# Output tiles of an attention loaded beside its last head, and transposes of integers moved behind the next projection

**Profiler page.** How to read it: one execution, slowest core, us unless ns; L and a number is a source line. 1 busy time by engine, 2 the same in 40 slices (tenths; PEclk the granted TensorE clock), 3 DMA queues, 4 the chain that set the end, 5 groups by cost and what they waited for, 6 DMA issues and landing times.

```text
span 3392.1 us, 63904 instructions; the slowest of 8 cores (3372.5 to 3392.1 us)
## 1 busy us (share of the span) xinstructions
PE 2994.9 (88%) x22000; PEld 1712.0 (50%) x22000; DVE 1509.9 (45%) x3148; ACT 2045.0 (60%) x2573; POOL 667.3 (20%) x729
## 2 busy tenths in 40 slices
PE   5899999999887899698999999998767999999995
PEld 3565666566553444355655655655333444444442
DVE  7532322333533777544444444433353444454543
ACT  4466666667684566366666666679344465555745
POOL 3312211211202444321121121120121010020202
PEclk9999999999998999899999999999898999999998
DMA  7200100100333333143343343235564011020202
GB/s 225 62 26 18 37 23 14 31 23 22 94 78 121 117 125 119 52 120 89 97 119 86 86 105 89 67 93 168 188 217 162 1 51 50 1 100 1 100 1 87
DMA packets 170275, 276.95 MB, mean 82 GB/s; under 512 B 25456, under 2 KB 107504, under 8 KB 169968
## 3 DMA queue, kind: packets, MB, share of 16 engines
q1 hardware_dynamic: 169968, 272.85, 27.2%
HBM read 191.00 MB, written 81.79 MB: 80 GB/s over the span
## 4 chain that ended last, share of the span: by engine, by line
PE 62%; DVE 12%; ACT 11%; issue 9%; DMA 4%; POOL 1%; SPq 1%; DVEq 0%; ACTq 0%; POOLq 0%
PE ps L686 61%; ACT junk L426 3%; ACT pf L1141 3%; DMA ao<-ao 2%; ACT yS L1239 1%; DMA rst<-woutT 1%; DVE kT L1455 1%; ACT yS L1265 1%; DVE x L1573 1%; DVE x L1620 1%; POOL xn L1748 1%; ACT qTt L1202 1%; DVE wb L1483 1%; DVE wf L1488 1%; DVE st_am L1585 1%
## 5 line engine op out<-in xcount | busy, mean ns | idle before, releaser
L1141 ACT ACTIVATE pf<-ps,negM 128x1024 bf16<-128x1024 f32 x896 | 984.2, 1115 | 436.4 <-PE ps L686 429.7
L686 PE MATMUL ps<-qT,kT 128*128 128x512 bf16 (+3 forms) x2304 | 647.8, 363 | 38.2 <-ACT pf L1141 20.3
L686 PE MATMUL ps<-xnT,wqk 128*128 128x512 bf16 x2048 | 596.1, 381 | 44.3 <-DVE kT L1455 18.5
L686 PE MATMUL ps<-v,pf 128*128 128x129 bf16 x7168 | 555.3, 220 | 1.4 <-ACT pf L1141 0.8
L686 PEld LDWEIGHTS ps<-v,pf 128*128 128x128 bf16 x7168 | 474.5, 97 | 157.8 <-issue 11.5
L686 PE MATMUL ps<-hT,W 128*128 128x512 bf16 x1536 | 355.3, 381 | 6.9 <-ACT yS L1265 5.5
L686 PE MATMUL ps<-wout,ao 128*128 128x512 bf16 x1024 | 258.3, 411 | 70.3 <-DMA ao<-ao 54.6
L686 PE MATMUL ps<-wv,xnT 128*128 128x256 bf16 x2048 | 281.8, 275 | 18.4 <-DVE kq L1431 6.4
L686 PEld LDWEIGHTS ps<-xnT,wqk 128*128 128x128 bf16 x2048 | 179.9, 97 | 233.3 <-issue 107.1
L1265 ACT ACTIVATE yS<-ps,bcol 128x512 bf16<-128x512 f32 x192 | 130.1, 679 | 250.1 <-PE ps L686 250.1
L686 PEld LDWEIGHTS ps<-qT,kT 128*128 128x128 bf16 x2304 | 195.2, 97 | 161.1 <-issue 78.0
(11 more groups left out here) (172 smaller groups left out, 3594.1 us busy)
## 6 DMA issues: line engine op xcount, KB each, us to landing
xr<-x SPq DMA_DIRECT2D x64, 512.0 KB, 3.0
qw<-qwT SPq DMA_DIRECT2D x48, 512.0 KB, 5.4
sc<-scT SPq DMA_DIRECT2D x384, 64.0 KB, 3.9
stage<-wqkvT SPq DMA_DIRECT2D x40, 512.0 KB, 4.9
xp<-x SPq DMA_DIRECT2D x32, 512.0 KB, 6.0
ao<-ot SPq DMA_DIRECT2D x128, 128.0 KB, 1.9
ao<-ao SPq DMA_DIRECT2D x32, 512.0 KB, 6.0
x<-x SPq DMA_DIRECT2D x32, 512.0 KB, 4.5
```

The lines of the kernel that those rows point to most:

```text
L686: return e.matmul(out, lhs, rhs, start=start, stop=stop, skip_group_check=True)
L1141: e.activation(M.pf[f % RF][:], M.pair(b), AF.Exp, bias=bias, scale=SCALE)._wait_ge(S.sm, n + 1).then_inc(S.ex)
```

**Starting point.**

| what | before |
|---|---|
| time, median of 3 runs | 3396.8 us |
| time of the profiled execution | 3393.6 us |
| its span, slowest core | 3392.1 us |
| TensorE matmul busy | 2994.9 us (88%) |
| ScalarE busy | 2045.0 us (60%) |
| VectorE busy | 1509.9 us (45%) |
| GpSimd busy | 667.3 us (20%) |
| mean granted TensorE clock, slowest core | 0.973 of full speed |

**Computes.**

```
def attn(x):      # 8 heads of 128, causal
    xn = x / max(norm(x), 1e-12) * sqrt(1024) * gamma
    q, k, v = split(xn @ w_qkv.T)
    out = softmax(causal(q * 128**-0.5 @ k.T)) @ v
    return out @ w_out.T
def ffn0(lhs):    # integers of 8 bits
    lhs_scale, rhs_scale = absmax over a row of lhs, a column of rhs, / 127
    q_lhs, q_rhs = clip(round(lhs / lhs_scale)), clip(round(rhs / rhs_scale))
    return (q_lhs @ q_rhs) * lhs_scale * rhs_scale
def ffn1(h):      # three blocks: linear, layernorm, gelu, linear, + h
    ...           # weights of 4 bits with scales, and a low-rank part

x = x + ln(attn(ln(x)))          # layer 0
x = x + ln(ffn0(ln(x)))
x = x + ln(attn(ln(x)))          # layer 1
x = x + ln(ffn1(ln(x)))
```

**Patch.** The first tiles of an attention's output (two pairs in layer 0, four in layer 1) get buffers of their own, in the space of keys and queries that the last head doesn't use, and are loaded at slots 16, 17, 24 and 25 of the last head. The next two pairs are loaded at the start of the projection's stage into the two old buffers. In layer 1 the residual's first two tiles are loaded at slots 40 and 44 as well, and some buffers change places to make room. The output weights are centred at slot 6 of eight instead of 4. Between the layers, the transposes of the quantised integers and ScalarE's copies of them move from the end of a round to behind the next round's first projection, and `dve_spread` moves behind the first product. In the first stage, the first pair's roots and coefficients are computed one round earlier, and the first units of weights one round later.

```diff
--- before.py
+++ after.py
@@ -24,6 +24,8 @@
 MAGIC = 12582912.0
 EPS = 1e-5
 LAG = 4
+
+AHEAD = (2, 4)
 RF = 8
 NSLOT = 72 * H
 
@@ -287,16 +289,16 @@
         self.z = [P(f"z{i}", [128, 1024], F32, "WK", 16384 + 4096 * i) for i in range(2)]
         self.c = [P(f"c{i}", [128, 1024], F32, "WK", 24576 + 4096 * i) for i in range(2)]
         self.ao = [P(f"ao{i}", [128, 8, 256], BF16, "WK", 32768 + 4096 * i) for i in range(2)]
+        self.aoq = [P(f"aoq{i}", [128, 8, 256], BF16, "KQ", 4096 * i) for i in range(4)]
         self.rsb = P("rsb", [128, 1024], F32, "WK", 40960)
         self.qb = [P("qb0", [128, 1024], BF16, "WK", 45056), P("qb1", [128, 1024], BF16, "X", 2048)]
         self.qTt = [P(f"qTt{i}", [128, 8, 128], BF16, "WK", FO + 16384 + 2048 * i) for i in range(2)]
         self.xn = [P(f"xn{i}", [128, 1024], BF16, "WK", FO + 20480 + 2048 * i) for i in range(2)]
 
-        self.x3 = [P(f"x3_{i}", [128, 1024], F32, "WK", 16384 + 4096 * i if i < 4 else FO + 4096 * i)
-                   for i in range(5)]
+        self.x3 = [P(f"x3_{i}", [128, 1024], F32, "WK", at) for i, at in enumerate((24576, 28672, 16384, 20480, FO + 16384))]
         self.W = [P(f"W{i}", [128, 8, 1024], BF16, *(("XN", 16384 * i) if i < 4 else ("V", 16384 * (i - 4))))
                   for i in range(6)]
-        at = [("KQ", 0), ("KQ", 8192), ("KQ", 16384), ("KQ", 24576), ("WQ", 0), ("WQ", 8192), ("WK", 0), ("WK", 8192)]
+        at = [("WQ", 0), ("WQ", 8192), ("KQ", 16384), ("KQ", 24576), ("KQ", 0), ("KQ", 8192), ("WK", 0), ("WK", 8192)]
         self.hT = [P(f"hT{i}", [128, 8, 512], BF16, *at[i]) for i in range(8)]
 
         self.zh = {f: [P(f"zh{f}_{t}", [128, 1024], F32, at[f - 1][0], at[f - 1][1] + 4096 * t) for t in range(2)]
@@ -354,6 +356,10 @@
 
         return self.ps[:, 4 + (2 * hq + g) % 3, 0:260].rearrange("p (a b) -> p a b", a=2)
 
+    def heads(self, l, R):
+
+        return self.aoq[R] if R < AHEAD[l] else self.ao[R % 2]
+
     def res(self, st, t):
 
         if st == 2:
@@ -371,7 +377,7 @@
 
     "rl rd rr rq rw wol woc fq0 fq1 fs0 fs1 fp fw fo0 fo1 "
 
-    "xd0 xd1 xd2 xd3 xd4 xd5 xd6 xd7 xo0 xo1 xo2 xo3 xo4 xo5 xo6 xo7 ap0 ap1 qld rsl "
+    "xd0 xd1 xd2 xd3 xd4 xd5 xd6 xd7 xo0 xo1 xo2 xo3 xo4 xo5 xo6 xo7 ap0 ap1 aq0 aq1 aq2 aq3 qld rsl "
 
     "zm zs zr x1 f2 nm g1 g2 cn iv pt pq tp te ym zk l2 m1 m2 "
 
@@ -566,6 +572,13 @@
             e.wait_ge(S.fm, HEAD_GROUPS[1, 6])
             e.dma_start(out=M.W[n][:], in_=io["wfold"][n].rearrange("(a p) o -> p a o", p=128)).then_inc(
                 (S.Wd0, S.Wd1, S.Wd2, S.Wd3)[n], 16)
+        if h == 7 and s in (16, 17, 24, 25) and (s - 16) % 8 + (s - 16) // 4 < AHEAD[l]:
+            load_heads(e, M, S, io, l, (s - 16) % 8 + (s - 16) // 4)
+        if l == 1 and h == 7 and s in (40, 44):
+            t = (s - 40) // 4
+            e.wait_ge(S.fm, HEAD_GROUPS[1, 6])
+            e.wait_ge(S.wk, unit_end(15))
+            e.dma_start(out=M.x3[t][:], in_=io["xr"][tile_rows(t), :]).then_inc((S.xd0, S.xd1)[t], 16)
         if i - 5 in QEND:
             hq = QEND[i - 5]
             e.wait_ge(S.ex, NRING * l + RING_T[hq] + 1)
@@ -575,10 +588,15 @@
 
 def load_heads(e, M, S, io, l, R):
 
-    n = 16 * l + R
-    need(e, S.zm, 2 * (n - 1))
-    e.dma_start(out=M.ao[R % 2][:], in_=io[f"ao{l}"][R]).then_inc(
-        (S.ap0, S.ap1)[R % 2], 16)
+    if R < AHEAD[l]:
+        hq = 64 * l + 56 + R // 2
+        e.wait_ge((S.od0, S.od1)[hq % 2], 16 * (hq // 2 + 1))
+        e.wait_ge(S.sm, NRING * l + RING_S[503] + 1)
+        e.dma_start(out=M.aoq[R][:], in_=io[f"ao{l}"][R]).then_inc((S.aq0, S.aq1, S.aq2, S.aq3)[R], 16)
+        return
+    if R >= AHEAD[l] + 2:
+        e.wait_ge(S.zm, 32 * l + 2 * (R - 1))
+    e.dma_start(out=M.ao[R % 2][:], in_=io[f"ao{l}"][R]).then_inc((S.ap0, S.ap1)[R % 2], 16)
 
 
 def sync_between(e, M, S, io):
@@ -592,10 +610,10 @@
                 e.wait_ge(S.xn, 32 + t - 7)
             e.dma_start(out=M.x1[t % 8][:], in_=io["x"][tile_rows(t), :]).then_inc(xd[t % 8], 16)
 
-    load_heads(e, M, S, io, 0, 0)
     loads(0)
-    load_heads(e, M, S, io, 0, 1)
     loads(1)
+    load_heads(e, M, S, io, 0, 2)
+    load_heads(e, M, S, io, 0, 3)
     e.wait_ge(S.rw, 128)
     e.dma_start(out=M.qrhs[:], in_=io["qr"].rearrange("(a p) o -> p a o", p=128)).then_inc(S.qld, 16)
     e.wait_ge(S.rsl, 16)
@@ -603,7 +621,7 @@
     loads(2)
     loads(3)
     for R in range(19):
-        if 1 <= R < 15:
+        if 3 <= R < 15:
             load_heads(e, M, S, io, 0, R + 1)
         if R >= 4 and R < 16:
             loads(R)
@@ -623,19 +641,15 @@
             e.wait_ge(S.xn, 64 + t - 4)
         e.dma_start(out=M.x3[t % 5][:], in_=io["xr"][tile_rows(t), :]).then_inc(xd[t % 5], 16)
 
-    for s in (S.xo0, S.xo1, S.xo2, S.xo3, S.xo4, S.xo5, S.xo6, S.xo7):
-        e.wait_ge(s, 64)
-    load_heads(e, M, S, io, 1, 0)
-    load(0)
-    load(1)
-    load_heads(e, M, S, io, 1, 1)
     load(2)
     load(3)
     load(4)
+    load_heads(e, M, S, io, 1, 4)
+    load_heads(e, M, S, io, 1, 5)
     for t in range(32):
         e.wait_ge(S.x1, 32 + t + 1)
         e.dma_start(out=io["xr"][tile_rows(t), :], in_=M.x3[t % 5][:]).then_inc(xo[t % 5], 16)
-        if t % 2 == 1 and 2 <= (t + 3) // 2 < 16:
+        if t % 2 == 1 and 6 <= (t + 3) // 2 < 16:
             load_heads(e, M, S, io, 1, (t + 3) // 2)
         if t >= 1 and t + 4 < 32:
             load(t + 4)
@@ -891,8 +905,12 @@
     if t >= behind:
         e.wait_ge(S.x1, n - behind + 1)
         e.wait_ge(S.zs, n - behind + 1)
-    e.wait_ge((S.ap0, S.ap1)[t // 2 % 2], 16 * (8 * l + t // 4 + 1))
-    ao = M.ao[t // 2 % 2]
+    R = t // 2
+    if R < AHEAD[l]:
+        e.wait_ge((S.aq0, S.aq1, S.aq2, S.aq3)[R], 16 * (l + 1 if R < 2 else 1))
+    else:
+        e.wait_ge((S.ap0, S.ap1)[R % 2], 16 * (7 * l + (R - AHEAD[l]) // 2 + 1))
+    ao = M.heads(l, R)
     for half in range(2):
         for j in range(NF):
             inst = mm(e, M.bank(b + half), ao[:, j, 128 * (t % 2):128 * (t % 2) + 128],
@@ -929,6 +947,9 @@
     for R in range(21):
         if R < 16:
             pe_project(e, M, S, 0, 2 * R)
+        if 2 <= R < 18:
+            quantised(2 * R - 4)
+            quantised(2 * R - 3)
         first_head(R, 0)
         if 2 <= R < 18:
             f0(2 * R - 4)
@@ -941,9 +962,6 @@
                 need(e, S.te, min(t + 3, 32))
                 pe_turn(e, M, S, 32 + t, M.xn[t % 2])
         first_head(R, 1)
-        if 1 <= R < 17:
-            quantised(2 * R - 2)
-            quantised(2 * R - 1)
     for a in range(4):
         pe_first_bound(e, M, S, 1, a)
 
@@ -1108,9 +1126,11 @@
             squares(e, M.xp[t % 8][:], M.st("ss4", t), S.o2, t + 1)
 
     for R in range(-3, 18):
+        if R == -2:
+            act_roots(e, M, S, 0, 0)
         if R + 3 < 16:
             sums(R + 3)
-        if 0 <= R + 2 < 16:
+        if 0 < R + 2 < 16:
             act_roots(e, M, S, 0, R + 2)
         if R >= 2 and R % 2 == 0:
             act_first_head(e, M, S, 0, (R - 2) // 2, 0)
@@ -1181,6 +1201,11 @@
             e.activation(M.st("sd3", a - 6, 2), M.st("v3", a - 6, 2), AF.Sqrt).then_inc(S.m2)
         if R < 16:
             act_project(e, M, S, squares, 0, a)
+        if 2 <= R < 18:
+            for t in (a - 4, a - 3):
+                e.wait_ge(S.tp, t + 1)
+                need(e, S.ym, t - 1)
+                e.activation(M.qTt[t % 2][:].rearrange("p a b -> p (a b)"), M.turned(4 + t % 2), AF.Copy).then_inc(S.te)
         first_head(R, 0)
         if R < 16:
             residual(a)
@@ -1195,11 +1220,6 @@
             act_project(e, M, S, squares, 0, a + 1)
             residual(a + 1)
         first_head(R, 1)
-        if 1 <= R < 17:
-            for t in (a - 2, a - 1):
-                e.wait_ge(S.tp, t + 1)
-                need(e, S.ym, t - 1)
-                e.activation(M.qTt[t % 2][:].rearrange("p a b -> p (a b)"), M.turned(4 + t % 2), AF.Copy).then_inc(S.te)
         if R < 16:
             e.wait_ge(S.g1, R + 1)
             e.activation(M.st("sd2", a, 2), M.st("v2", a, 2), AF.Sqrt).then_inc(S.g2)
@@ -1371,17 +1391,19 @@
             e.reduce_sum(M.st("sx2", t), M.xp[t % 8][:], axis=AX.X).then_inc(S.x2)
 
     for R in range(-3, 16):
-        if 0 <= R + 1 < 16:
+        if 0 < R + 1 < 16:
             dve_coefficients(e, M, S, own, 0, R + 1)
         if R >= 0:
             dve_turned(e, M, S, 0, 2 * R)
             dve_turned(e, M, S, 0, 2 * R + 1)
         if 0 <= R + 2 < 16:
             dve_spread(e, M, S, own, 0, R + 2, (S.x2, 2 * R + 6))
+        if R == -2:
+            dve_coefficients(e, M, S, own, 0, 0)
         if R + 3 < 16:
             sums(R + 3)
         for n in range(8):
-            if R == (n - 2 if n < 4 else n + 3):
+            if R == (n - 1 if n < 4 else n + 3):
                 dve_unit(e, M, S, own, n, FRONT[n])
         if R == 14:
             dve_first_bound(e, M, S, 0, 0)
@@ -1525,7 +1547,7 @@
         for b in range(48 if l == 1 and h < 7 else 0):
```

(6 more changed lines are left out.)

**Predicted.** The stages around the two attentions were taken as bound by their order, not by one engine. Gains of 11 + 17 + 8 + 16 + 6 + 1 = 59 us, taken as 53, gave 3344 us, most likely between 3316 and 3378.

**After the run.** Run time went down by 1.1%.

The change made the kernel faster by 1.1%: the ratio to the kernel before is 0.9887, with a 95% interval from 0.9858 to 0.9916. About half of all executions of either kernel had a die at a lower clock, so the medians over all of them (3466.21 before, 3477.19 after) say nothing, the ratios go by the others, and where the profiled execution was such a one the other die is read. The profiled execution took 3358.57 us, its span on the slowest core is 3357.0 us against 3392.1 before.

The account below looks back on a forecast made before the run.

Parts of the forecast that it names:

- a discount: Whole kernel: the sum of 59 us taken as 53 us, as some will turn into other waits.
- the early pairs: Second projection, six of sixteen pairs loaded ahead: about 17 us of waits and an estimated 8 us of slow matmuls gained.
- the last heads: Last head: centring two slots later lets one more group of queries through; 6 us gained, though new transfers share the queue.
- A term that came out larger than forecast: Between the layers: transposes of the integers and their copies leave the chain; 1 us a round, 16 us gained.
- The rival that I named: Matmul behind transposes waits for copies, 4 us in sixteen rounds; last-head loads delay weights: 3410 us; no separate chance given.
- The first loads: First tile load of each layer's output projection, 5.36 and 5.67 us on the chain: both go, 11 us gained.
- the other ten: Waits for attention output tiles besides the two first loads: 43.6 us in ten, nearly all in the second projection.
- The slow matmuls: Second projection: matmuls that ran slowly after the early pairs' waits, 8 us gained as an estimate.
- The first pair's factors: First stage: computing them earlier gives 1 us, since that stage is full of later work.

**Why the prediction was right in direction and wrong in its parts.**

The prediction was 3344 us, from 3316 to 3378. The ratio puts the time at 3396.8 x 0.9887 = 3358 us, 38 us less and not 53. The sum was 59 us before a discount; the stretches of eight cores give 31 to 32 us, the slowest core's span 35.1. The steps that failed are the early pairs, forecast at 25 us and worth 9.9, and the last heads, forecast to gain and longer in sum. A term that came out larger than forecast covered part of it, which is luck.

**Main cause.** Most of the gain is the order between the layers. Each round, the transposes of the integers waited for VectorE to empty a bank and stood ahead of the next projection; ScalarE's copies of them stood ahead of its squares, and VectorE waited for those. I forecast that transposes and copies would leave the chain of waits behind the next projection, and they did: the chain after has neither. With that reorder alone in the kernel before, the stage went from 401.1 to 376.8 us and the kernel to 0.9935. 20.2 us of it came with the transposes and copies, and 4.1 us with VectorE's taking the product ahead of `dve_spread`, a move for which the sum had no term. The size was too small: I had taken 1 us a round, 16 us; it was 1.7 us (21.5 to 19.8), 24.9 us for the stage. The rival that I named had two halves, and both came true: the matmul behind the transposes waits for the copies, 19.1 us over sixteen rounds, and the loads beside the last head delayed the weights. The kernel didn't become slower, as 31.0 us of TensorE's waits for VectorE's product and 9.0 us of its waits for the bank went. With the old order put back into the changed kernel the ratio was 0.9981, with 1 inside its interval (0.9956 to 1.0007), so all the rest of the change is worth 6 us or may be nothing.

**The first loads, 11 us: right.** The wait ahead of the first projecting matmul fell from 8.37 to 2.79 us in layer 0 and from 8.88 to 2.99 in layer 1 on the slowest core, 11.5 us in sum. What is left is the last store's landing. The two waits were 17.3 us before, longer than the two transfers of 5.36 and 5.67 us by which I had counted them, so of the 54.6 us of waits for tiles the other ten were 37.3 us and not 43.6.

**The early pairs, 17 us of waits and 8 us of slow matmuls: mis-sized.** The stage gave 9.9 us. The six pairs held only 10.4 us of waits behind the first, in two waits of 5.12 and 5.26 us, and the stage's waits for tiles fell from 37.3 to 28.8 us, 8.5 and not 17. Two things lie behind it. Two of the six pairs lay in the two buffers at the head of the stage before, too, so only four pairs ran at the faster pace: 24.9 us for two pairs before, 10.0 for one after, 4 x 2.45 = 9.8 us. And part of the waits changed its name: TensorE waited for GpSimd's `xn` 16.2 us before and 21.8 us after in that stage. The slow matmuls (5.30 and 6.57 us for sixteen behind those two waits, in place of 3.62) are inside that pace; they held 4.6 us and not 8.

**The last head, 6 us gained by centring the weights two slots later: wrong, it lost.** I wrote that new transfers share the queue and then gave the term the other sign. Layer 1's head grew from 83.8 to 88.2 us although 5.9 us of wait for the first tile had left it, so 10.3 us were lost. With the 3 MB of early tiles and residuals issued behind the last output weights the head took 79.5 us, so 8.7 us of them were these transfers (6.4 us against another execution of the same head, which took 85.9): they stood with the 2 MB loads of `W` in the queue ahead of the weights, whose loads went from 5 to 7.5 us up to 11.79, and VectorE waited for those ahead of a normalisation. Centring the weights two slots later shows no gain: at slot 4 with everything else changed the head took 85.0 us. In layer 0 the head fell by 1.1 us and not by 5.6. Three kernels with the change's loads in layer 0 (one with layer 1's loads late, one with the old order between the layers, one with the centring at slot 4) took 95.6 to 96.5 us there against its 99.3, and the three with the old loads 100.4 to 102.6. Engines stop beside a store of the integer scales in this head, for times that vary from core to core and kernel to kernel, so the 3 us between the change and these three can't be laid to an edit of that head.

**The first pair's factors, 1 us: nothing.** The stretch to layer 0's last head took 932.1 before and 932.9 after.

Put together, the gain was 9 us more than forecast between the layers, 15 us less for the early pairs and 20 us less in the heads (17 us forecast with the first loads, 3 us lost). That is 26 us too little, nearly all of the way from 59 to the 31 to 32 us measured, and the discount of 6 us did not cover it.

**What to carry to other kernels.**

In a ring of engines whose programs are in order, look for the instruction that waits for a bank and has independent work behind it: moving it behind that work, with what hangs on it, gained 24 us here, though it made a new wait of 19 us. A load that is moved out of a gap lands in a queue where something else is on the path; ask which load follows it there, and issue the early one behind the last load that somebody waits for (the head took 79.5 us that way and 88.2 the other). Where prefetched buffers are few, count the extra buffers times the difference in pace (4 x 2.45 us here, against 9.9 measured), since the pace behind them was the old one.

**What the runs showed that I had not expected.**

A store of 4 KB cost more than all the early loads gained. The integer scales go out in pieces of 4 bytes at the start of layer 0's last head: the store took 20.6 us to land in the kernel before and the 512 KB load of output weights behind it 23.0 us. Stored in pieces of 32 bytes, the same data landed in 2.3 to 3.5 us and let the load behind it land in 3.8 to 5.6 us on the eight cores. Layer 0's last head became 13.1 us shorter (99.3 to 86.2), or 9 to 10 us against the 95.6 to 96.5 of three kernels close to the change, and the ratio to the kernel before was 0.9839 in place of 0.9887. In that kernel the scales stand in another order than the product reads them, so a kernel for use must put them back in order; what that costs was not measured. The Trainium skill, page "DMA: Bandwidth & Descriptors", section "Rules for kernel authors", says that a non-contiguous last dimension lowers to one descriptor per element and should be rearranged; the trace agrees: from 925 to 970 us there were 2296 packets under 512 B in the kernel after and 1392 with the contiguous store, 904 fewer, where 1024 pieces had become 128.

ScalarE and VectorE stopped in that window, with nothing of the program to wait for: 12.9 and 13.8 us in the kernel after on one core, 4.5 and 4.6 us in the kernel before on the same core, none with the contiguous store on any core. They vary: on other cores ScalarE stopped 2.8 to 13.1 us after and 2.3 to 10.5 us before. The Trainium skill, page "Runtime: NRT & Kernel Launch", section "Instruction fetch mechanics", says that a sequencer fetches the next block of its instructions over a DMA queue of its own. The trace has DMA queues called `instruction`, and on that core they moved no packet from 933 to 956 us in the kernel after but three with the contiguous store; that fits, but no run here shows that this fetch is what was held up.
